# Graph convolutions: several columns' sums in one PSUM bank, and constant matmuls between the columns

### What is the reference?

```python
def _rgcn_conv(x, src, dst, etype, basis, comp, root, bias):
    W = jnp.einsum('rb,bio->rio', comp, basis)
    seg = dst * r + etype
    agg = jax.ops.segment_sum(x[src], seg, num_segments=n * r)
    cnt = jax.ops.segment_sum(jnp.ones_like(seg, x.dtype), seg, num_segments=n * r)
    mean = (agg / jnp.maximum(cnt, 1.0)[:, None]).reshape(n, r, -1)
    return jnp.einsum('nri,rio->no', mean, W) + x @ root + bias

h = jax.nn.relu(_rgcn_conv(h, ..., basis1, comp1, root1, bias1))
out = _rgcn_conv(h, ..., basis2, comp2, root2, bias2)
```

### What was edited?

The columns of a convolution are taken in batches that share one PSUM bank: two columns of 256 f32 in the first convolution, four of 128 in the second. Three banks are used in turn, so TensorE may start batch b when batch b - 3 has been added. TensorE signals once for a batch, and VectorE and GpSimd count batches. Behind each batch come three matmuls for each of its columns (six or twelve): `ones3` [128, 128] by `bias3` [128, 512], both bf16 and constant, into bank 3, which nothing reads. Group buffers, one-hot matrices and block work stay as they are.

```diff
-        columns = [g.bank[j][:, 0:SUMMED * NARROW] for j in range(TG)]
+        WIDTH = SUMMED * NARROW
+        BATCH = 512 // WIDTH
+        NBANKS = 3
+        FILL = 3
+        columns = [[g.bank[k][:, j * WIDTH:(j + 1) * WIDTH] for j in range(BATCH)] for k in range(NBANKS)]
+        unread = g.bank[3]
...
+        def batches(group):
+
+            return -(-before(group) // BATCH)
...
-                need(pool, s_pass, before(group - NGA + 1))
+                need(pool, s_pass, batches(group - NGA + 1))
...
-                for j in range(n):
-                    c = group * TG + j
-                    need(pe, s_sum, c - (TG - 1))
-                    equal = hot[group % NHOT][:, j, :]
-                    ins = nc.tensor.matmul(columns[j][:, 0:P], got[k][:, j, :], equal, start=True, stop=True)
-                    if COUNTED:
-                        ones16 = equal.bitcast(BF16).rearrange("p (n t) -> p n t", t=2)[:, :, 1]
-                        ins = nc.tensor.matmul(columns[j][:, P:], g.ones3[:, :], ones16, start=True, stop=True)
+                for first in range(0, n, BATCH):
+                    b = (group * TG + first) // BATCH
+                    need(pe, s_sum, (b - (NBANKS - 1)) * BATCH)
+                    for j in range(first, min(first + BATCH, n)):
+                        to = columns[b % NBANKS][j - first]
+                        equal = hot[group % NHOT][:, j, :]
+                        ins = nc.tensor.matmul(to[:, 0:P], got[k][:, j, :], equal, start=True, stop=True)
+                        if COUNTED:
+                            ones16 = equal.bitcast(BF16).rearrange("p (n t) -> p n t", t=2)[:, :, 1]
+                            ins = nc.tensor.matmul(to[:, P:], g.ones3[:, :], ones16, start=True, stop=True)
                     ins.then_inc(s_pass, 1)
+                    for _ in range(FILL * BATCH):
+                        nc.tensor.matmul(unread[:, :], g.ones3[:, :], g.bias3[:, :], start=True, stop=True)
...
-                need(dve, s_pass, before(group - NHOT + 1))
+                need(dve, s_pass, batches(group - NHOT + 1))
...
-                dve.wait_ge(s_pass, c + 1)
-                v.scalar_tensor_tensor(to, columns[j].rearrange("p (a n) -> p a n", n=NARROW), 1.0, to, ALU.mult, ALU.add).then_inc(s_sum, 1)
+                dve.wait_ge(s_pass, c // BATCH + 1)
+                v.scalar_tensor_tensor(to, columns[c // BATCH % NBANKS][c % BATCH].rearrange("p (a n) -> p a n", n=NARROW), 1.0, to, ALU.mult, ALU.add).then_inc(s_sum, 1)
```

### Where does the old version spend its time?

One profiled execution on the slowest core, in us unless ns is written; L12 is line 12 of the kernel. 1 busy time (PEld: TensorE's weight loads), 2 busy tenths in 40 slices (PEclk: granted clock), 3 DMA queues, 4 the chain that ended last, 5 costly groups with the idle time before them and its releaser, 6 DMA issues. The chain is left out here.

```text
span 8096.8 us, 101910 instructions
## 1 busy us (share of the span) xinstructions
PE 5715.8 (71%) x28281; PEld 4143.6 (51%) x28365; DVE 3999.7 (49%) x10900; ACT 2085.8 (26%) x4143; POOL 5275.4 (65%) x5105
## 2 busy tenths in 40 slices
PE   5676777778888876777777777676576766765555
PEld 3443444447777765555555555554455545554434
DVE  6555555557888864444444444444233333333333
ACT  5555555554444433111111111111000000000000
POOL 3555555558888875666666666664666666666665
PEclk8988888889999987666666666666555555556667
DMA  5545545459999975111111111111111111111111
GB/s 148 139 137 138 142 136 139 121 130 188 190 192 190 189 157 158 50 51 51 51 51 51 51 51 52 50 51 40 49 52 51 51 51 51 51 51 51 51 51 44
DMA packets 816532, 748.55 MB, mean 92 GB/s; under 512 B 126421, under 2 KB 719249, under 8 KB 815637
## 3 DMA queue, kind: packets, MB, share of 16 engines
q1 hardware_dynamic: 578020, 401.11, 18.8%
q0 software_dynamic: 237296, 340.25, 18.3%
q10 hardware_dynamic: 630, 0.39, 0.0%
HBM read 574.58 MB, written 165.86 MB: 91 GB/s over the span
## 5 line engine op out<-in xcount | busy, mean ns | idle before, releaser
L2168 POOL DMA_INDIRECT got<-h_dram,etcol x3322 | 3205.5, 965 | 1699.2 <-issue 971.8
L2291 DVE SCALAR_TENSOR_TENSOR hacc<-bank,hacc 128x256 f32 (+1 forms) x3322 | 1178.1, 355 | 2930.0 <-remote 1585.1
L2180 PE MATMUL bank<-share,got 128*128 128x128 f32 x4436 | 1185.8, 409 | 839.9 <-DVE hacc L2291 619.9
L2180 PEld LDWEIGHTS bank<-share,got 128*128 128x128 f32 x4436 | 960.5, 284 | 1318.4 <-issue 1118.7
L1653 POOL DMA_INDIRECT msg_dram<-total,idx x1008 | 969.3, 962 | 743.0 <-ACT total L1270 443.5
L1668 POOL DMA_INDIRECT acc_dram<-total,idx x653 | 1022.9, 1566 | 211.8 <-issue 200.2
L2207 PE MATMUL bank<-rcnt,chosen 7*128 7x512 f32 (+45 forms) x784 | 743.4, 1047 | 286.3 <-issue 231.1
L2180 PE MATMUL bank<-hot,got 128*128 128x128 f32 x2208 | 600.6, 414 | 414.5 <-DVE hacc L2291 333.2
L2180 PEld LDWEIGHTS bank<-hot,got 128*128 128x128 f32 x2208 | 484.8, 288 | 655.4 <-issue 526.6
L2233 ACT ACTIVATE hacc<-ones_f 128x2048 f32<-128x2048 f32 (+1 forms) x196 | 290.8, 1484 | 1585.8 <-issue 848.0
L2229 ACT ACTIVATE flat<-bank 128x128 f32<-128x128 f32 x196 | 54.3, 277 | 2489.4 <-PE bank L2189 1109.9
(11 more groups left out here) (273 smaller groups left out, 8723.4 us busy)
## 6 DMA issues: line engine op xcount, KB each, us to landing
edges<-in_edge_attr SPq DMA_DIRECT2D x415, 256.0 KB
unit<-msg_dram SPq DMA_DIRECT2D x616, 129.0 KB
got<-h_dram,etcol POOLq DMA_INDIRECT x3322
low<-rows_dram SPq DMA_DIRECT2D x164, 256.0 KB
win<-split_dram SPq DMA_DIRECT2D x416, 96.0 KB
low<-rows_dram SPq DMA_DIRECT2D x252, 128.0 KB
acc_dram<-zeros SPq DMA_DIRECT2D x200, 128.0 KB
made<-acc_dram SPq DMA_DIRECT2D x147, 128.0 KB, 3.3
```

The costliest lines, as they stand in the source:

```text
L2168: pool.indirect_dma_start(got[k][:, j, :], None, g.h_dram[which][:, :], bass.IndirectOffsetOnAxis(ap=source[:, c:c + 1], axis=0)).then_inc ...
L2180: ins = nc.tensor.matmul(columns[j][:, 0:P], got[k][:, j, :], equal, start=True, stop=True)
L2291: v.scalar_tensor_tensor(to, columns[j].rearrange("p (a n) -> p a n", n=NARROW), 1.0, to, ALU.mult, ALU.add).then_inc(s_sum, 1)
```

### How fast was the old version?

| | |
|---|---|
| time, median of 3 runs | 8103.65 us (8092.33 to 8120.39) |
| the profiled execution's own time | 8098.57 us |
| its span | 8096.8 us |
| mean granted TensorE clock | 0.733 |
| busy: TensorE matmul, weight load | 5715.8 us (71%), 4143.6 us (51%) |
| busy: VectorE, ScalarE, GpSimd | 3999.7 us (49%), 2085.8 us (26%), 5275.4 us (65%) |

### What was expected?

The prediction took GpSimd's gather floor and TensorE's work with fill, about equal, as the bound. Savings of 1661 x 0.12 + 1661 x 0.17, about 480 us, less some 40 us for TensorE's stalls, gave 7660 us, range 7420 to 8080.

### Faster or slower?

The kernel now needs 1.8% more time.

| | before | after |
|---|---|---|
| time, median of 8 runs each | 8103.25 us (8092.33 to 8120.39) | 8252.38 us (8241.58 to 8272.45) |
| ratio, 95% interval | | 1.0184 (1.017 to 1.0198) |
| span of the profiled execution | 8096.8 us | 8245.4 us |
| mean granted TensorE clock | 0.733 | 0.915 |

The change makes the kernel 1.84% slower. VectorE's additions of columns begin at 3163.7 us and end at 8078.0 us before, and begin at 3166.4 us and end at 8229.3 us after: 4914 us became 5063 us, so the whole loss lies in the convolutions, 0.045 us for each of 3322 columns.

A forecast was written before the change was run, and what follows sets the result against it.

The forecast's parts named there:

- The clock would come near full: In both convolutions, dense work from the fill would hold TensorE's granted clock near full, against 0.60 to 0.62 before.
- The outcome named as the strongest on the slower side: Clock stays near 0.6: fill costs 1.1 us a column, TensorE needs over 2 us, about 10500 us; slower: 0.19.
- TensorE would be occupied for 1.34 and 1.22 us a column: First and second convolution at full clock: old work 0.68 and 0.56 us a column plus 0.66 us of fill.
- GpSimd's gathers would set a floor of 1.24 us a column: In both convolutions, each gather takes 0.964 us and 0.27 us of issue, so no column goes below 1.24 us.
- The deeper run-ahead would cover most stalls above that floor: TensorE running six and twelve columns ahead, not four, would cover most stalls, such as VectorE's 988 us in 2200 us.
- 1.35 and 1.28 us a column, and 440 us less: Pace in first and second convolution, from 1.47 and 1.45 us: about 480 us less, reduced by some 40 us for TensorE's stalls.

### Why was the prediction wrong?

The main cause of the outcome: the pace of the convolutions was not TensorE's, neither by its clock nor by its run-ahead, but that of TensorE's signals, which reach VectorE and GpSimd late as long as GpSimd issues indirect gathers. A faster clock and a deeper run-ahead had nothing to give there, and the fill (the constant matmuls that bought the clock) added more work than the clock gave back. With the same bytes loaded without indirection the late signals are gone and the kernel before takes 6337 us, against 8050 us with its gathers in the same rounds; without the fill the changed kernel takes 8104 us, and with it 8252 us.

- **The clock would come near full: right.** It rose from 0.62 and 0.60 to 0.94 and 0.90 in the two convolutions. The outcome named as the strongest on the slower side, that the clock stays at 0.6 and the kernel takes 10500 us, did not come.
- **TensorE would be occupied for 1.34 and 1.22 us a column: met in the first convolution, by luck in part, and 4% low in the second.** It measured 1.34 and 1.27 us. In the second, the fill measured 1030 us over 1463 columns, 0.70 us a column, where 0.66 was taken; the older work measured 0.56, as taken. Since that older work had taken 0.94 us, the higher clock gave back 0.38 us and the fill took 0.70. In the first, two errors cancel: the fill's rows took 1036 us over 1386 columns, 0.75 us where 0.66 was taken, and the rest 0.60 us where 0.68 was. The split is rough, as rows of neighbouring matmuls overlap.
- **GpSimd's gathers would set a floor of 1.24 us a column: right as a floor, but it was not reached.** A gather still takes 0.96 us and comes 1.25 us after the one before it where nothing holds it up. But a column took 1.45 to 1.52 us in the two kernels, and in the kernel before GpSimd waited 727 us for buffers while TensorE waited 77 us for gathered rows.
- **The deeper run-ahead would cover most stalls above that floor: this is the step that failed.** The stalls were read as TensorE being held to four columns ahead of VectorE, which six or twelve would cover. Batches in shared banks without any fill took 890 of the 1192 us of those waits away and left the time at 8104 us, ratio 1.0005 (0.999 to 1.0019). The waits that count are VectorE's "remote" ones (those whose sender the profile does not show), for signals of products that by the record had ended some us before: 1585 us before, 1773 us without the fill, 1630 us with it. No run-ahead shortened them; with hardly any gathers they are 44 us, and with plain loads in place of gathers VectorE's waits end on the products themselves. The row was in view before the prediction, 988 us in 2200 us, and was counted as something that depth would cover.
- **Hence 1.35 and 1.28 us a column, and 440 us less: wrong.** A column takes 1.52 and 1.50 us. The 0.045 us a column, 149 us in all, that came on top are the fill's: none costs nothing, one matmul a column 0.31%, three 1.84%.

Why the fill shows through only in part: with all but the first gathers of each convolution left out, the changed kernel takes 7276 us and the kernel before 6335 us, so without the gathers the change costs 941 us. Beside the gathers most of it hides, and 149 us remain. Without gathers a column takes 1.23 us in the changed kernel and 0.94 us in the kernel before; beside them it takes 1.45 to 1.52 us. That TensorE therefore lacks the slack to catch up after a late signal is an argument from these paces; no run isolates it. It fits the one matmul a column that costs 32 us and the three that cost 149.

It was not TensorE's work either: with the columns' products in bf16, which takes a third off TensorE's work in a column (busy time times clock), the kernel before takes 8075.5 us, 0.3% less, and without the products with the relation weights 0.6% less. Nor do the late signals come from how a block's ten products are made: put apart in the bank in place of accumulated, or with the bias added over 128 rows in place of one, the kernel takes the same time (ratios 0.9996 and 0.999).

What stays open is first how the gain without indirection divides. From the first to the last addition the kernel before takes 4914 us and the kernel with plain loads 3163 us (3152.0 to 6315.4 us), 1751 us less. By an estimate from the spacing, the gathers' floor is 3322 x 1.25 = 4150 us; prompt signals alone would then save some 760 us, and the slower issue of the gathers would keep the other 990 us or so. No run separates the two.

Why signals come late while gathers run isn't shown either. The trace's own record of the semaphores, by which the engines signal, narrows it down. In the kernel before, the signals of the four products that end by 6599.7 us are recorded at 6605.82, 6605.86, 6605.90 and 6605.95 us, 0.04 us apart, though the products start at least 0.22 us apart. In its second convolution 296 of the 1202 recorded signals came less than 0.06 us after the one ahead; with plain loads none did, and the smallest distance was 0.22 us. So signals were held up and let go together, behind the multiplying itself; whether the writes of the products or the signals alone were held isn't shown. With gathers the trace also lacks a part of these records (1202 of 1661; with plain loads none is lacking), so what a single wait is put down to is less sure there.

The Trainium skill's "Perfetto Trace Analysis", section "Per-instruction lifecycle: what the profiler-reported window actually captures", says that the end of a TensorE instruction in the profile is computed from its size rather than observed, and that the propagation of its signal lies outside the recorded window. The trace fits that, with additions that start 3.0 us and more than 6 us after the recorded end of products on which they depend. So the idle time of the waiting engine, and not the end of TensorE's row, tells when the signal was there.

### What carries over to other kernels?

A low clock and long waits of TensorE are no proof that TensorE sets the pace: take work away from it, or take away the work of the engine beside it, before buying clock with extra work. "Remote" waits are a stall of their own where the sender looks finished; depth need not cover them, so ask what else runs whenever they occur. An engine that runs ahead and waits for buffers, as GpSimd here, does not set the pace by its own time, and its instructions may still hold up the others. Dummy work off the path can cost time: here three constant matmuls a column cost 149 us. That the lost slack is the reason is an argument, not shown.

### What did the runs show of the hardware?

- **An indirect gather is dear on the issuing engine, not in the transfer.** 128 rows of 512 bytes take GpSimd 0.965 us, 1.25 us from start to start; 128 consecutive rows, also 64 KB, 0.538 us. Of the 16 DMA engines' time the two take 0.25 and 0.23 us. The loop ran at 0.79 us a column (1200 us over 1528) with plain loads. The Trainium skill's "DMA: Bandwidth & Descriptors", section "SWDGE vs HWDGE vs iDMA", says that for DMAs issued from GpSimd, plain and indirect, software on GpSimd computes the descriptors; the two durations agree with a cost that depends on the kind of access and not on the bytes.
- **In these runs signals of TensorE reached the waiting engine late only beside indirect gathers.** An addition came 0.04 us after the recorded end of the products in the stretch with few gathers, and 3.0 us and more than 6 us after it in the stretches with gathers; VectorE's "remote" waits were 1585 us in all with gathers and 44 us with few, and with plain loads its waits ended on TensorE's products (703 and 338 us). Beside the gathers signals came in bursts 0.04 us apart, closer than the products start (0.22 us).
- **The clock rose by itself when the stalls went, in the second convolution.** With plain loads or with few gathers the kernel before got 0.84 there, without any fill, against 0.60. In the first convolution it hardly rose: 0.67 and 0.68, against 0.62, though TensorE was occupied for 85% and 87% of the time.
